# Second cross-attention: 32-row score tiles, maxima by query, halved weighing

### What does this kernel compute?

```python
def _L1_xattn_ref(query, key, value, Wq, Wk, Wv, Wo):   # query 1024 x 128, key = value = context 6404 x 128
    h, d = 16, 8
    q, k, v = query @ Wq.T, key @ Wk.T, value @ Wv.T
    ...
    scale = emb_dim ** (-0.5)
    scores = jnp.einsum('bhsd,bhtd->bhst', q * scale, k)
    weights = jax.nn.softmax(scores, axis=-1)
    heads = jnp.einsum('bhst,bhtd->bhsd', weights, v)
    ...
    return out @ Wo.T
...
x = x + _L1_xattn_ref(_layernorm(x, axis=-1), ctx_1024, ctx_1024, ...)
```

### What was edited?

Each score matmul now takes only the 32 rows of its head, straight from the key and query tiles, so that the tiles with zeros and the copies of key and value tiles go. In the pass for the maxima, 128 queries are the weights and 512 keys move (13 chunks, the last with 260 keys), so that the queries lie on partitions and a reduction over the free axis gives each part's maximum. There are 52 maximum steps for a pair in place of 51, each with two slots of two banks. The weighing is issued in two halves of 256 queries, between which scores stand. The last pair is cut into two blocks of 256 queries, whose exponential steps take two key tiles each. When no maxima are left, the score matmuls of a maximum step are issued again into the free slots and nobody reads them. The output heads have tiles of their own, and the loops are written out. Repeated assignments of input arrays, outside the kernel, are dropped too. The diff, cut to its core (most removed lines stand in the listing above):

```diff
...
+        heads = [outer.sb(f"heads{g}", [P, T]) for g in range(G)]
...
-            q_diag = [ph.sb(f"q_diag{b}", [P, GH, BANK], F32R) for b in range(Q_RING)]
...
-            def put_on_diagonal(pool, p):
-                for j in range(GH):
-                    rows = slice(j * ROWS, (j + 1) * ROWS)
-                    pool.dma_start(q_diag[p % Q_RING][rows, j, :].bitcast(F32),
-                                   q_heads[p // 2][rows, p % 2 * BANK:(p % 2 + 1) * BANK].bitcast(F32))\
-                        .then_inc(q_placed, 16)
...
-            run_max = ph.sb("run_max", [P, GH, BANK])
-            key_tile = [ph.sb(f"key_tile{s}", [P, P], F32R) for s in range(UNROLL)]
-            max_key_tile = [ph.sb(f"max_key_tile{s}", [P, P], F32R) for s in range(UNROLL)]
-            value_tile = [ph.sb(f"value_tile{s}", [P, GH * VC]) for s in range(UNROLL)]
+            M_SLOTS, E_RING, P_RING = 2, 3, 12
+            QB = P
+            MC = -(-S // BANK)
+            HALF = BANK // 2
+            LAG = 6
+            BLOCKS = [(g, b * BANK, BANK) for g in range(G) for b in range(2)]
+            BLOCKS[-1:] = [(G - 1, BANK, HALF), (G - 1, BANK + HALF, HALF)]
+            NB = len(BLOCKS)
+            PART = MC
+            M_STEPS = [(b, r) for b in range(NB) for r in range(BLOCKS[b][2] // QB * MC)]
+            E_STEPS = [(b, s) for b in range(NB) for s in range(-(-KT * BLOCKS[b][2] // BANK))]
+            m_end = [max(t for t, (c, _) in enumerate(M_STEPS) if c == b) + 1 for b in range(NB)]
+            e_at = {}
+            for b, s in E_STEPS:
+                at = m_end[b] + LAG + s
+                e_at[max(at, max(e_at, default=0) + 1)] = (b, s)
+            STEPS = max(e_at) + 3
+            turn_at = {m_end[b] + 1: b for b in range(NB)}
+
+            def max_step(t):
+                return M_STEPS[t] if 0 <= t < len(M_STEPS) else None
+
+            def exp_step(t):
+                return e_at.get(t)
+
+            def queries(b):
+                g, q0, nq = BLOCKS[b]
+                return g, slice(q0, q0 + nq)
+
+            units = []
+            for t in range(len(M_STEPS) + 2):
+                if t in turn_at:
+                    units.append(("turn", turn_at[t], None, None))
+                if max_step(t):
+                    units += [("max", *max_step(t), h) for h in (1, 0)]
+            unit_at = {unit: n for n, unit in enumerate(units)}
+            exp_at = {step: a for a, step in enumerate(E_STEPS)}
+
+            def reduced_to(n):
+                return n + 1
+            part_max = [ph.sb(f"part_max{b}", [P, GH, BANK // QB, PART]) for b in range(2)]
             probs = [ph.sb(f"probs{r}", [P, BANK]) for r in range(P_RING)]
+            max_hi = ph.sb("max_hi", [GH * BANK // QB, P], F32R)
+            max_lo = ph.sb("max_lo", [GH * BANK // QB, P], F32R)
             banks = ph.ps("banks", [P, 8, BANK])
+            ps_m = [banks[:, 2 * r:2 * r + 2, :] for r in range(M_SLOTS)]
+            ps_e = [banks[:, 2 * M_SLOTS + r, :] for r in range(E_RING)]
...
+                    for b in range(NB):
+                        g, at = queries(b)
+                        nt = (at.stop - at.start) // QB
+                        sp.wait_ge(max_done, reduced_to(unit_at["turn", b, None, None]))
                         for j in range(GH):
                             for r, part in enumerate((max_hi, max_lo)):
                                 row = j * ROWS + 3 * HD + r
...
+                    def exp_scores(b, s, j):
+                        g, at = queries(b)
+                        rows = slice(j * ROWS, (j + 1) * ROWS)
+                        n = exp_at[b, s] * GH + j
+                        if n >= E_RING:
+                            pe.wait_ge(exp_done, n - E_RING + 1)
+                        nq = at.stop - at.start
+                        tiles = range(s * (BANK // nq), min((s + 1) * (BANK // nq), KT))
+                        for x, k in enumerate(tiles):
+                            last = nc.tensor.matmul(ps_e[n % E_RING][:, x * nq:(x + 1) * nq],
+                                                    keys[rows, g, k * P:(k + 1) * P], q_heads[g][rows, at],
+                                                    start=True, stop=True)
+                        last.then_inc(e_ready, 1)
+
+                    def take_slot(n):
+                        if n >= M_SLOTS:
+                            pe.wait_ge(max_done, reduced_to(n - M_SLOTS))
+
+                    def max_tiles(b, r, h, n):
+                        g, at = queries(b)
+                        i, c = divmod(r, MC)
+                        q = slice(at.start + i * QB, at.start + (i + 1) * QB)
+                        cut = slice(c * BANK, min((c + 1) * BANK, S))
+                        for x in range(2):
+                            rows = slice((2 * h + x) * ROWS, (2 * h + x + 1) * ROWS)
+                            last = nc.tensor.matmul(ps_m[n % M_SLOTS][:, x, 0:cut.stop - cut.start],
+                                                    q_heads[g][rows, q], keys[rows, g, cut], start=True, stop=True)
+                        return last
+
+                    def max_scores(b, r, h):
+                        n = unit_at["max", b, r, h]
+                        take_slot(n)
+                        max_tiles(b, r, h, n).then_inc(m_ready, 1)
+
+                    def turn_maxima(b):
+                        n = unit_at["turn", b, None, None]
+                        pe.wait_ge(max_found, b + 1)
+                        take_slot(n)
+                        nc.tensor.transpose(ps_m[n % M_SLOTS][:, 0, 0:P], neg_max[:, :], consts["ident"][:, :])\
+                            .then_inc(m_ready, 1)
+
+                    def weigh(b, s, half):
+                        g, at = queries(b)
+                        a, nq = exp_at[b, s], at.stop - at.start
+                        k = s if nq == BANK else 2 * s + half
+                        if half == 0:
+                            pe.wait_ge(exp_done, (a + 1) * GH)
+                            if s == 0 and b:
+                                pe.wait_ge(heads_kept, b)
+                        if k >= KT:
+                            return
+                        cut = slice(half * HALF, (half + 1) * HALF)
+                        to = cut if nq == BANK else slice(0, HALF)
                         for j in range(GH):
+                            last = nc.tensor.matmul(ps_o[j * ROWS:j * ROWS + VC, to], values4[:, k, g * GH + j, :],
+                                                    probs[(a * GH + j) % P_RING][:, cut], start=k == 0, stop=k == KT - 1,
                                                     skip_group_check=True)
...
+                    for t in range(STEPS):
+                        m, e, before = max_step(t), exp_step(t), exp_step(t - 2)
+                        idle = t > max(turn_at)
+                        if t in turn_at:
+                            turn_maxima(turn_at[t])
+                        if before:
+                            weigh(*before, 0)
+                        if e:
+                            if e[1] == 0:
+                                pe.wait_ge(max_placed, (e[0] + 1) * 128)
+                            exp_scores(*e, 0)
+                            exp_scores(*e, 1)
+                        if m:
+                            max_scores(*m, 1)
+                        elif idle and e:
+                            pe.wait_ge(max_done, reduced_to(len(units) - 1))
+                            max_tiles(e[0], 0, 1, 0)
+                        if before:
+                            weigh(*before, 1)
+                        if e:
+                            exp_scores(*e, 2)
+                            exp_scores(*e, 3)
+                        if m:
+                            max_scores(*m, 0)
+                        elif idle and e:
+                            max_tiles(e[0], 0, 0, 1)
...
+                    def exponential(b, s, j):
+                        a, nq = exp_at[b, s], BLOCKS[b][2]
+                        n = a * GH + j
+                        wide = min(BANK, KT * nq - s * BANK) if nq < BANK else BANK
+                        act.wait_ge(e_ready, n + 1)
+                        if n >= P_RING:
+                            act.wait_ge(pv_done, (n - P_RING) // GH + 1)
+                        nc.scalar.activation(probs[n % P_RING][:, 0:wide], ps_e[n % E_RING][:, 0:wide], ACT.Exp,
+                                             scale=scale).then_inc(exp_done, 1)
...
+                    def reduce_unit(b, r, h):
+                        i, c = divmod(r, MC)
+                        n = unit_at["max", b, r, h]
+                        dve.wait_ge(m_ready, n + 1)
+                        nc.vector.tensor_reduce(part_max[b % 2][:, 2 * h:2 * h + 2, i, c],
+                                                ps_m[n % M_SLOTS][:, :, 0:min(BANK, S - c * BANK)], AX, ALU.max)\
+                            .then_inc(max_done, 1)
+
```

(125 more changed lines are left out.)

120 lines of the change are left out of this document (12 added, 108 removed).

### Where does the old version spend its time?

The page is one execution under the profiler, slowest core; times in us unless marked ns, Lnnn a source line. Parts: engine busy times, 40 slices in busy tenths (PEclk is TensorE's granted clock), DMA queues, the critical chain, the costliest instruction groups (busy, mean ns, idle before and its releaser), DMA issues. The chain is left out here.

```text
span 2450.9 us, 45518 instructions
## 1 busy us (share of the span) xinstructions
PE 2283.1 (93%) x12457; PEld 1463.1 (60%) x12458; DVE 1760.0 (72%) x2358; ACT 1475.8 (60%) x2828; POOL 55.4 (2%) x108
## 2 busy tenths in 40 slices
PE   7999999989998987966999999999999999999993
PEld 5888888857997875623555554555555555555332
DVE  6888888866665544899777777777777777777007
ACT  5777777746564321600566666666666666666994
POOL 0000000000000001000000000000000000000000
PEclk9999999999998997998899999999999999999995
DMA  4000000000000110110212112121121121111110
GB/s 132 7 7 6 6 6 6 0 3 1 0 0 27 32 51 26 53 29 26 52 50 52 49 50 52 50 51 50 49 52 51 47 54 49 47 50 45 37 35 23
DMA packets 193558, 86.60 MB, mean 35 GB/s; under 512 B 76181, under 2 KB 189210, under 8 KB 193242
## 3 DMA queue, kind: packets, MB, share of 16 engines
q1 hardware_dynamic: 190426, 83.59, 12.7%
q0 software_dynamic: 3072, 2.24, 0.4%
HBM read 21.98 MB, written 0.52 MB: 9 GB/s over the span
## 5 line engine op out<-in xcount | busy, mean ns | idle before, releaser
L1771 DVE TENSOR_TENSOR ca1s_run_max<-ca1s_banks,ca1s_run_max 128x1024 f32<-128x1024 f32 x800 | 938.3, 1218 | 228.0 <-PE ca1s_banks L1652 227.6
L1723 ACT ACTIVATE ca1s_probs<-ca1s_banks 128x512 f32<-128x512 f32 x1530 | 793.1, 603 | 502.0 <-PE ca1s_banks L1645 499.9
L1652 PE MATMUL ca1s_banks<-ca1s_q_diag,ca1s_max_key_tile 128*128 128x512 f32 x1632 | 642.4, 409 | 50.3 <-DVE ca1s_run_max L1771 37.8
L1645 PE MATMUL ca1s_banks<-ca1s_q_diag,ca1s_key_tile 128*128 128x512 f32 x1632 | 658.4, 420 | 1.5 <-ACT ca1s_probs L1723 1.4
L1645 PEld LDWEIGHTS ca1s_banks<-ca1s_q_diag,ca1s_key_tile 128*128 128x128 f32 x1632 | 301.7, 188 | 401.5 <-ACT ca1s_probs L1723 327.6
L1624 PE MATMUL ca1s_banks<-ca1s_probs,ca1s_value_tile 128*9 128x512 f32 x3060 | 408.7, 595 | 0.2 <-issue 0.2
L1652 PEld LDWEIGHTS ca1s_banks<-ca1s_q_diag,ca1s_max_key_tile 128*128 128x128 f32 x1632 | 303.1, 192 | 153.3 <-DVE ca1s_run_max L1771 64.4
L400 ACT ACTIVATE sa_turned_hi<-sa_ps_turn 128x512 fp32r<-128x512 f32 x256 | 139.3, 596 | 121.3 <-PE sa_ps_turn L281 121.2
L434 DVE TENSOR_REDUCE sa_neg_max<-sa_ps_scores 128x1 f32<-128x1024 f32 x128 | 155.6, 1216 | 45.1 <-PE sa_ps_scores L271 45.1
L492 DVE TENSOR_TENSOR sa_turned_lo<-sa_ps_turn,sa_turned_hi 128x512 fp32r<-128x512 f32 x256 | 163.6, 680 | 2.4 <-ACT sa_turned_hi L400 2.4
L362 ACT ACTIVATE sa_probs<-sa_ps_scores,sa_neg_max 128x1024 f32<-128x1024 f32 x128 | 142.6, 1114 | 4.8 <-DVE sa_neg_max L434 4.8
(11 more groups left out here) (368 smaller groups left out, 2387.1 us busy)
## 6 DMA issues: line engine op xcount, KB each, us to landing
ca1s_max_key_tile<-ca1s_keys SPq DMA_DIRECT2D x408, 64.0 KB, 1.8
ca1s_key_tile<-ca1s_keys SPq DMA_DIRECT2D x408, 64.0 KB, 1.8
ca1s_value_tile<-ca1s_values SPq DMA_DIRECT2D x408, 18.0 KB, 1.7
ca1k_ctx<-in_ctx_t SPq DMA_DIRECT2D x17, 192.0 KB, 2.4
early_ctx_t<-in_ctx_t SPq DMA_DIRECT2D x1, 3202.0 KB, 11.8
sa_w<-in_w_heads SPq DMA_DIRECT2D x16, 192.0 KB, 2.4
moe_w_in<-in_w_moe_in SPq DMA_DIRECT2D x8, 352.0 KB, 3.2
ca1s_q_diag<-ca_q_heads POOLq DMA_DIRECT2D x32, 64.0 KB, 2.2
```

Source lines behind the costliest of these rows:

```text
L1645: nc.tensor.matmul(score_bank(e, s, j), key_tile[s][:, :], q_diag[e % Q_RING][:, j, :], start=True, stop=True).then_inc(e_ready, 1)
L1652: last = nc.tensor.matmul(max_slot(m, s, j // 2)[:, j % 2, :], max_key_tile[s][:, :], q_diag[m % Q_RING][:, j, :], start=True, stop=True)
L1723: nc.scalar.activation(prob_slot(e, s, j), score_bank(e, s, j), ACT.Exp, scale=scale)\
L1771: nc.vector.tensor_tensor(run, max_slot(m, s, half), run, ALU.max)\
```

### How fast was the old version?

| quantity | value |
|---|---|
| median of 3 runs | 2452.59 us |
| profiled execution, span | 2450.9 us |
| TensorE matmul busy | 2283.1 us (93%), 12457 instructions |
| TensorE weight load busy | 1463.1 us (60%) |
| VectorE busy | 1760.0 us (72%) |
| ScalarE busy | 1475.8 us (60%) |
| running maxima on VectorE (L1771) | 938.3 us, 1218 ns each |
| exponentials on ScalarE (L1723) | 793.1 us, 603 ns each |

### What did the forecast say?

TensorE was taken as the limit before and VectorE after; stage terms summed to 1309 us before (129, 1060, 120) and 1084 after (128, 779, 59, 118), a gain of 225, giving 2228 us, range 2180 to 2330.

### What happened to the run time?

Run time went down by 11.7%.

The kernel after takes 2166.28 us (four runs, 2166.06 to 2169.83) against 2453.2 us, a ratio of 0.8833 (95% interval 0.8821 to 0.8846): 286.9 us less. The prediction had 2228 us and a range whose lower end was 2180.

The account below looks back on a forecast made before the run.

Parts of the forecast that it names:

- TensorE sets the pace before: Maxima and exponentials together, kernel before: TensorE without a gap, 148.7 busy of 150 us, 3.02 us a key tile.
- Matmuls on different row groups overlap, at least two at a time: Score matmuls after: eight cost about 1.0 us instead of 1.84, halved weighing about 1.2, TensorE 2.2 us a step.
- VectorE becomes the limit: Maxima and exponentials together, after: VectorE's 2.36 us for two maxima limits a step, against TensorE's 2.2.
- The copies of key and value tiles held up nobody: Kernel before: these copies disappear with the change, but no engine waited for them; no gain was counted.
- The turns of the maxima before cost nothing that counts: One transpose in place of seventeen, eight times, may give as much as waits take, 15 to 20 us; left out.
- 15 to 20 us of new waits: After, VectorE and TensorE closely coupled over two slots: waits may take back 15 to 20 us; not in the sum.
- 852 us in the sum: Both passes together, after: 330 full steps, 779 us, 28 short ones, 59 us, and 6 steps of maxima alone.
- the 2.36 us for the two maxima of a step: VectorE's time for two maxima, read from the timeline before; 330 full steps at it are 779 us.
- the short steps: Last chunk of 260 keys: 28 short steps beside exponentials, held by ScalarE at 2.1 us, are 59 us.
- The rest, the stretches ahead, with one pass alone and behind: Maxima alone 129 us before, 128 after; last steps of exponentials 120 before, 118 after.
- The way in which it could have ended slower: If 32-row matmuls do not overlap: 3.25 us a step over 358 steps, near 2552 us; chance of slower 0.05.
- the halves of the weighing: TensorE's step after: halved weighing about 1.2 us against 1.05 before, about 1.4 with two more mode switches without overlap.

### Why was the prediction right in its mechanism and too small in its size?

The main cause of the 286.9 us (2453.2 to 2166.28 us) is that score matmuls of 32 rows, each on a row group of its own, run up to four at a time on TensorE. That took TensorE off the limit in the stretch where maxima and exponentials run together, and this stretch fell from 1106.6 to 826.0 us. The number that shows it: with every score matmul taking all 128 rows again, and all else of the change left in, the kernel took 2610.59 us at a granted clock of 1.00 in that stretch, 444 us more than the kernel after and 155 us more than the one before. The eight scores of a step then took 2.25 us instead of 1.07, and a step 3.34 us instead of 2.28.

The forecast was 2228 us, range 2180 to 2330, a gain of 225 us. Point by point:

- TensorE sets the pace before, with 3.02 us a key tile: right. It was busy 1094.87 of 1106.60 us there.
- Matmuls on different row groups overlap, at least two at a time, eight scores cost 1.0 us, and TensorE then needs 2.2 us a step: right. Four start within 0.01 us in one half of a step, the eight scores cost 1.07 us and a step 2.17. At a granted clock of 0.50 four scores took 0.73 us on four row groups, 1.16 us on two and 2.00 us on one. Whether two at a time would have been enough stays open: with two row groups the clock stayed at 0.50 and the kernel took 3004.98 us.
- VectorE becomes the limit: right. It is busy 809.85 of the 826.00 us, and twelve of its reductions follow each other without a gap at 2.28 us a step.
- The copies of key and value tiles held up nobody: right as far as the traces go. Between 1200 and 2250 us of the kernel before, no wait of TensorE, VectorE or ScalarE ended on a copy. They are gone in the 128-row kernel too, and it is slower than the kernel before.
- The turns of the maxima before cost nothing that counts: this was the step that failed most. A turn reduces a block's running maxima and puts them into the queries, and the sum held nothing for it, as it was set against 15 to 20 us of new waits, which weren't counted either. The stretch with both passes took 1106.6 us before, and 6 tiles at 2.27 us and 351 at 3.02 are 1074: 33 us are left. A turn lengthened two tiles from 3.02 to 4.52 and 5.45 us, 3.9 us together, and the six turns inside the stretch are 24 us. The other 9 us lie at its ends, which hold a turn each; at its start the granted clock was 0.51 for 25 us. With each turn's transposes and reductions done twice, the kernel before took 24 us more, 3.0 us a turn. The new waits came about as sized: VectorE idled 16.9 us before its reductions in the whole stage.
- The stretch with both passes after, 852 us in the sum (6 steps of maxima alone and 838 us), took 826.0, 26 us less, and this is the balance of terms that missed both ways. A round over all keys, 12 full steps and a short one, took 28.8 us where the sum had 30.4, 45 us less over 28 rounds. Some 28 us of that are the 2.36 us for the two maxima of a step: it was read where VectorE had waited, and an operation that starts after a gap takes 1.23 us, while the next one adds 1.13. Fed without a gap, twelve take 13.66 us, 2.28 us a step, which is what maxima alone had shown before. The other 17 us are the short steps, which the sum had held by ScalarE at 2.1 us: they took about 1.5. Some 19 us came on top that the sum left out: the turns and the copies of the heads, 11 us of VectorE, and waits at the start and at the block changes, where the clock was at 0.50 for a while.
- The rest, the stretches ahead, with one pass alone and behind, gave 5.9 us where 3 were forecast. 33, 26 and 3 us are the 62 us between the forecast of 225 and the 287 us measured.
- The way in which it could have ended slower, 3.25 us a step and 2552 us if 32-row matmuls did not overlap, was sized about right for full clock: 3.34 us and 2610.59 us without overlap. But it did not see the clock. With 32-row matmuls that really did not overlap, all on one row group, the granted clock stayed at 0.50 and the kernel took 3661.17 us.

Nor did the prediction see what the halves of the weighing are for: it counted them only as a small cost. With the weighing whole, VectorE waited 0.74 us for its slot at full clock, a step took 2.58 us, the clock was 0.50 in parts of the stretch, and four runs took 2326.5 to 2461.1 us. The repeated scores at the end bring nothing: without them the kernel took 2167.51 us, with the clock at 1.00 in that stretch all the same.

### What carries over to other kernels?

A score matmul with a short contraction is better put on its own 32 rows than into a zeroed 128-row tile, if the scores that stand next to each other in the queue take different row groups; here eight then cost 1.07 us instead of 2.25. Keep the long work of the same engine in pieces shorter than the consumer's time for one slot: the weighing in one piece cost 0.30 us a step at full clock. Look at the granted clock of every variant, since those with scores on one or two row groups ran at 0.50 while TensorE was shown as busy throughout. When a sum is made from a steady period, compare it with the length of the whole stretch: what is left over (33 us here) is a term of its own. And the cost of an operation for a stretch that will have no gaps is taken from rows without gaps.

### What did the runs show of the hardware that was not expected?

- The granted clock did not follow the busy share that the profile shows. With all scores on one row group, and also on two, TensorE was busy 1280 of 1280 us and the clock stayed at 0.50 (1.2 GHz). The same instructions over 128 rows had 1.00 (2.4 GHz) with TensorE as busy, and four row groups side by side had 0.97 to 1.00. The Trainium skill, "TensorE: Matmul & The Clock Gate", Part 1, says that activity releases the throttle. The runs agree that there are these two levels, but in the two kernels at 0.50 matmuls without a pause did not release it.
- With maxima alone the kernel after is granted 0.50 for 114.9 us, the kernel before 0.94 for 116.1 us. The number of rows is not what sets them apart there: the kernel with the new order and all 128 rows was granted 0.51 too. It costs the kernel after nothing, because VectorE sets the pace. The clock came back to 1.00 within 20 us of the first exponentials.
- At each of the six block changes in the stretch with both passes, the kernel after fell to 0.50 for 3 to 7 us, after the heads of one block were copied and as the next block's weighing began (6.5 us from 1285.0), and VectorE then waited 0.4 to 0.5 us before some reductions.
- The same kernel can go back and forth between the two levels in one stretch, as the one with the whole weighing did, and its time then varies by 5.8% from run to run (2326.5 to 2461.1 us).
